# Attention: order of the maximum matmuls and the score matmuls within half a step

**Trace summary.** The page is one execution under the profiler, slowest core; times in us unless marked ns, Lnnn a source line. Parts: engine busy times, 40 slices in busy tenths (PEclk is TensorE's granted clock), DMA queues, the critical chain, the costliest instruction groups (busy, mean ns, idle before and its releaser), DMA issues. The chain is left out here.

```text
span 2537.8 us, 41914 instructions
## 1 busy us (share of the span) xinstructions
PE 2420.9 (95%) x15862; PEld 1472.0 (58%) x15862; DVE 1662.5 (66%) x3236; ACT 1526.1 (60%) x1922; POOL 243.4 (10%) x332
## 2 busy tenths in 40 slices
PE   7999999999999999999999999999989999999998
PEld 4567664444444444444444443667768888888886
DVE  3555678888888888888888885577644234433442
ACT  3334347777777777777777788677744344434442
POOL 4220000010010110100100102111100000000000
PEclk9999999999999999999999999999999999999999
DMA  4557861111101111011111011211140000000000
GB/s 172 207 202 276 310 230 43 58 58 54 36 28 58 58 54 58 10 54 58 58 54 43 21 58 43 88 67 67 42 183 20 6 25 25 25 0 25 25 17 9
DMA packets 80350, 185.59 MB, mean 73 GB/s; under 512 B 11506, under 2 KB 31474, under 8 KB 73458
## 3 DMA queue, kind: packets, MB, share of 16 engines
q1 hardware_dynamic: 80180, 183.32, 20.5%
HBM read 106.72 MB, written 76.04 MB: 72 GB/s over the span
## 5 line engine op out<-in xcount | busy, mean ns | idle before, releaser
L1613 ACT ACTIVATE probs<-ps 128x1024 f32<-128x1024 f32 (+3 forms) x960 | 892.7, 938 | 294.4 <-PE ps L1235 284.0
L1884 DVE TENSOR_REDUCE cmax<-ps 128x1 f32<-128x512 f32 (+4 forms) x1408 | 731.2, 569 | 129.9 <-PE ps L1140 129.9
L1260 PE MATMUL ps<-probs,v_aug 128*32 128x256 f32 (+2 forms) x6656 | 547.9, 401 | 3.4 <-ACT o_st L1620 1.0
L1140 PE MATMUL ps<-k_stack,q_stack 64*128 64x512 f32 (+4 forms) x1920 | 481.9, 391 | 43.3 <-DVE cmax L1884 24.4
L1235 PE MATMUL ps<-q_stack,k_stack 64*128 64x512 f32 (+2 forms) x1920 | 454.5, 467 | 1.4 <-ACT probs L1613 1.1
L1235 PEld LDWEIGHTS ps<-q_stack,k_stack 64*128 64x128 f32 x1920 | 181.3, 184 | 360.5 <-issue 238.7
L1140 PEld LDWEIGHTS ps<-k_stack,q_stack 64*128 64x128 f32 x1920 | 291.9, 185 | 149.2 <-DVE cmax L1884 77.0
L1881 DVE CUSTOM_DVE_ANT_0 masked<-ps,mask_qk 128x512 bf16<-128x512 f32 x512 | 332.9, 688 | 42.5 <-PE ps L1140 28.9
L1760 ACT ACTIVATE full<-ps,cols 128x512 f32<-128x512 f32 x128 | 88.0, 688 | 280.9 <-PE ps L1391 280.9
L1260 PEld LDWEIGHTS ps<-probs,v_aug 128*32 128x32 f32 x6656 | 132.0, 108 | 196.8 <-issue 159.7
L968 POOL TENSOR_SCALAR_AFFINE_SELECT probs<-probs 128x256 f32<-128x256 f32 x256 | 104.5, 408 | 1187.8 <-ACT probs L1613 1187.8
(11 more groups left out here) (221 smaller groups left out, 2820.4 us busy)
## 6 DMA issues: line engine op xcount, KB each, us to landing
k_stack<-k_hi SPq DMA_DIRECT2D x32, 544.0 KB
ffw_in<-ffw SPq DMA_DIRECT2D x8, 1408.0 KB, 8.8
ffw_hi<-ffw_hi_st SPq DMA_DIRECT2D x8, 1408.0 KB, 4.8
ffw_lo<-ffw_lo_st SPq DMA_DIRECT2D x8, 1408.0 KB, 5.7
k_stack<-k_lo SPq DMA_DIRECT2D x16, 544.0 KB
v_in<-v_rows SPq DMA_DIRECT2D x16, 544.0 KB, 7.5
q_stack<-q_hi SPq DMA_DIRECT2D x32, 256.0 KB
ffw_h<-ffw_hi SPq DMA_DIRECT2D x2, 4096.0 KB, 14.5
```

Source lines behind the costliest of these rows:

```text
L1140: nc.tensor.matmul(chunk_ps[(ti, m)][:, 0:w], q_stack[par][rows, hl // 2, q0:q0 + P], k_stack[par][rows, hl // 2, first:first + w], start= ...
L1260: mm = nc.tensor.matmul(po_ps[VW * hl:VW * (hl + 1), at:upto], v_aug[par][:, k, VW * hl:VW * (hl + 1)], p_t, start=s == 0, stop=s == len(E ...
L1613: nc.scalar.activation(probs[:, n % NP_SLOTS, :, first:TILE], score_ps(b, pair)[:, :, first:TILE], ACT.Exp, scale=SCALE).then_inc(exp_done, 1)
L1884: nc.vector.tensor_reduce(dst, chunk, AX.X, ALU.max).then_inc(max_taken, 1)
```

**Starting point.**

- time, median of 3 runs: 2536.9 us (2536.76 to 2539.52)
- profiled execution: 2539.51 us, span 2537.8 us
- TensorE matmul busy: 2420.9 us (95% of the span)
- VectorE busy: 1662.5 us (66%)
- ScalarE busy: 1526.1 us (60%)
- granted TensorE clock over the span: 0.991

**Reference program.**

```python
tokens = jnp.concatenate([jnp.broadcast_to(P, (Bb, NPERSIST, D)), mem_tok, x], axis=1)
N = tokens.shape[1]
dh = D // HEADS
aqkv = tokens @ Wqkv_attn.T
q, k, v = jnp.split(aqkv, 3, axis=-1)
...
scores = jnp.einsum('bhnd,bhmd->bhnm', q, k) / jnp.sqrt(jnp.float32(dh))
causal = jnp.tril(jnp.ones((N, N), bool))
scores = jnp.where(causal, scores, jnp.float32(-1000000000.0))
attn = jax.nn.softmax(scores, axis=-1)
o = jnp.einsum('bhnm,bhmd->bhnd', attn, v).transpose(0, 2, 1, 3).reshape(Bb, N, D)
```

**Patch.** In each half of a step the pair of maximum matmuls is issued ahead of the pair of score matmuls; it came behind it. The value matmuls stay where they are. Nothing else is changed.

```diff
                     def scores_and_maxima(pair):
+                        maxima(b, pair)
                         after, x = divmod(b + AHEAD, BLOCKS_UNIT)
                         if not (after and last):
                             slot_free(u, SLOT_OF[("scores", x, pair)], last)
                             scores(u + after, par ^ after, x, pair)
-                        maxima(b, pair)
 
                     scores_and_maxima(0)
                     values(u, par, b, lambda: scores_and_maxima(1))
```

**Predicted.** The prediction took TensorE to bound the stretch; with no matmul added or removed and each half again 1.23 us, the terms summed to zero, within a few us for waits, giving 2536 us, range 2518 to 2555 us.

**Outcome.** Change in run time: +0.58%.

The changed kernel takes 2553.24 us (median of four runs, 2551.07 to 2555.16) against 2537.49 us for the kernel before on the same chip (2536.76 to 2539.52): 15.75 us more, a ratio of 1.0058 with a 95% interval of 1.0046 to 1.0070. The profiled execution has a span of 2549.3 us at a granted clock of 0.994; from 1000 to 1100 us the clock is 1.00, as before. It is slower by more than 0.2%; the forecast was no change.

The account below looks back on a forecast made before the run.

Parts of the forecast that it names:

- the three steps of a half change owner and not length: TensorE, each half: values to maxima 0.57 us, to scores 0.34 us, to values 0.32 us, again 1.23 us.
- mostly 512 columns: TensorE, each half: scores and maxima are both pairs of 64-row matmuls of mostly this width, so their exchange keeps step lengths.
- the exponentials' delay costs nothing: ScalarE, each half: exponentials start later, but all scores shift alike and are two steps ahead of their values; no cost.
- VectorE and its banks keep their rhythm: VectorE and its three banks: the interval from one pair of maxima to the next stays, so they see the same rhythm.
- a wait which holds up scores in place of values costs the same: TensorE at maxima: a bank wait holds up scores and values instead of values; a few us better or worse hidden.
- The strongest way to the other side: Late banks waited for behind values: every half 1.28 us, half of 601 wide pairs add 15 us, 2552 us; slower 0.30.

**Why the prediction was wrong.**

The forecast was no change, 2536 us with a range of 2518 to 2555 us; the measured time of 2553.24 us lies in the range, but 15.75 us, 0.6%, over the kernel before.

**The main cause, shown.** The change costs 1.11 us in each of fourteen units (a unit is four heads of one batch entry and takes 77.37 us before). 0.64 us of it arise at the two changes of tile in a unit, where the values, the products of the exponentials with v, go from one tile of 512 queries to the next. The first values of a tile wait until ScalarE has copied the last tile out of the accumulator; in ScalarE's program that copy stands behind an exponential, whose scores TensorE computes in the second half of the tile's last step; and these scores now stand behind a pair of maxima. The intervals from the last values of a tile to the first of the next grew from 2.54 and 2.54 us to 2.78 and 2.95 us, and the trace lists 12.7 us of waiting for the copy where it listed 1.0. With the copy moved ahead of that exponential, and nothing else, the changed kernel took 2536.35 us and the intervals 2.40 us, below even the 2.54 us of the kernel before, which the copy holds too. With the copy moved in both kernels, and VectorE's work ahead of the 16-column maxima cut in both, the intervals are equal within 0.01 us. The 0.17 us by which one change of tile is longer than the other go, as the rows read, to a bank: its pair of maxima takes 0.68 us against 0.50, and the scores behind it end that much later. No run lifted that wait alone.

**The second cause, shown.** 0.39 us per unit arise in the four halves whose maxima have 16 columns, 0.10 us in each. With VectorE's work ahead of them cut, so that no bank was waited for, the halves took 1.01 us with the scores first and 1.11 us with the maxima first; the wait itself adds 0.16 to 0.21 us to either order. So it is the order: from the first pair of matmuls to the second and from there to the values, with a short pair between the wide pair and the values it takes 0.34 and 0.10 us, with a short pair ahead of the wide one 0.13 and 0.40 us. That the wide pair's weights load in the open behind 16 columns is how the rows look (0.47 us for a score matmul instead of 0.39 or 0.40); no run changed the load alone.

The Trainium skill's page "TensorE: Matmul & The Clock Gate", section "Step-by-step: what each phase is for", says that matmuls stay in program order and only weight loads are pulled ahead of them. This case's trace agrees: the loads of the second pair begin 0.11 us behind those of the first, while the first pair runs, and the matmuls come in the order of the program. The Trainium skill's page "TensorEngine Tiling (Array Packing)", section "Key Properties", says that a change of the tiling mode drains TensorE. The trace is in line with it: the value matmuls use tiles of 128 x 32, scores and maxima tiles of 64 x 128, and the weight loads sit idle 0.41 us behind the values' in the wide halves. No run here changed a tile shape, so the drain is not shown as the reason.

**Step by step.**

- That the three steps of a half change owner and not length was right for wide halves: 0.34, 0.33 and 0.56 us after, against 0.34, 0.32 and 0.57 before, and 1.23 and 1.28 us in both kernels. It failed for the halves of 16 columns, which the sum had passed over with the words "mostly 512 columns": 0.39 us per unit, about 5.5 us in fourteen units.
- That the exponentials' delay costs nothing, as the scores are two steps ahead of their values, was the step that failed most. It looked at one reader of ScalarE's work. At a change of tile the values wait for another, the copy, that stands in the same queue behind a delayed exponential: 0.64 us per unit, about 9 us in fourteen units.
- That VectorE and its banks keep their rhythm was right in the main. The waits of the maxima went from 43.3 to 46.1 us, and in the 16-column halves the bank wait is the same in either order within 0.01 us. But that a wait which holds up scores in place of values costs the same did not hold at one change of tile: there the copy hangs on the scores, and the bank wait ahead of them shows as 0.17 us per unit.
- The strongest way to the other side, that every half would take the longer 1.28 us, gave 2552 us. The time came out close to it by luck, as the mechanism did not occur: the wide halves still take 1.23 or 1.28 us, as before. Its sum was too large as well. It let half of 601 wide pairs lose 0.05 us; in the trace before, 13 of the 22 halves of a unit with two wide pairs and no longer wait take 1.23 us, which gives about 10 us in fifteen units and not 15. A total that agrees says nothing of the cause.

**What stays open.** 0.08 us per unit in other intervals, with gains and losses of 0.03 to 0.12 us in the steps of the diagonal blocks, were not taken apart. The 2.2 us that the last unit gained lie where the granted clock fell in the profile before: 0.57 from 1566 to 1574 us, most of it at 1.2 GHz, at the change of tile of that unit, at which TensorE waits in both profiles; in the profile after it is 1.00 from 1560 to 1605 us. Three intervals between value groups there take 6.42 us before and 4.04 us after. Whether the order of the matmuls has a part in that fall is not shown.

**What to carry to other kernels.**

An exchange of two pieces of work on an engine that takes them in order is not free because they are equally long in the common case: look at the odd shapes, and at the rare steps where one piece feeds another engine's queue. Follow that queue one entry further than the direct reader; here a copy that waited behind an exponential cost more than all the common halves. Where a short and a long pair share a stretch between two groups of another tile shape, try the long pair first: with 16 and 512 columns it was 0.10 us per half shorter here.

**What the runs showed of the hardware that was not expected.**

A pair of 16-column matmuls is passed in 0.10 us when it stands behind a 512-column pair and ahead of the values, and the whole half then takes 1.01 us instead of 1.23. The same pair ahead of the 512-column one leaves the half at 1.11 us, though the matmuls are the same. And undoing the change in four halves of sixty gave 16 us where the change had cost about 5.5 there: those halves fell to 1.01 us, as far as with VectorE's work cut, so the wait for a bank, 0.16 to 0.21 us per half, had gone too. That VectorE gets more time there, with the half ahead maxima first and this one last, is read from the order.
